# Scores one unit later and a mask written by ScalarE in a post-norm transformer with windowed attention

## The chip, the cores and the metric

The kernel runs on one core of a Trainium2 chip. Its engines work side by side: TensorE (PE) multiplies matrices and turns tiles, VectorE (DVE) and ScalarE (ACT) work on vectors, GpSimd (POOL) on vectors in SBUF alone, and SyncE (SP) issues the DMAs. Each runs its own instructions in the order in which they are written, and they wait for one another through semaphores. The metric is the device time of one execution in microseconds.

## The reference

The input is 8 sequences of 512 rows by 128 columns. One causal attention layer with 16 heads and a layer norm come first; then six layers of windowed attention and a gated feed-forward network; then a second layer norm.

```python
x = layernorm(x + causal_attention(x))
y = x
for i in range(6):
    q, k, v = heads(y @ Wqkv[i])
    q = rotary(l2norm(q) * q_scale[i])
    k = rotary(l2norm(k) * k_scale[i])
    sim = q @ k2.T * 8; sim = where(mask, -max, sim)
    y = softmax(sim) @ v2 @ Wo[i] + y
    xn = norm(y) * ln_g[i] + ln_b[i]
    a, gate = split(xn @ W1[i] + b1[i])
    y = a * gelu(gate) @ W2[i] + b2[i] + y
out = layernorm(x + y)
```

There are 16 heads of 64 columns and windows of 32 rows; a row sees its own window and the one before (`k2`, `v2`), as far as the mask lets it. Ahead of both halves of a layer, the second half of the columns is shifted down by one row.

## The kernel before

The first attention takes some 590 us and is not touched. The rest is one long written-out loop over **units**. A unit is 128 rows of a sequence and 8 of the 16 heads, so one layer of one sequence, an **iteration**, has 8 units (u0 to u7: four blocks of rows for the first half of the heads, four for the second), and 6 layers by 8 sequences make 48 iterations and 384 units. All data between layers stay in SBUF (`stream`).

Every engine has a function `step(n)` that is written out for n = 0, 1, 2, ...; in step n an engine works on several units at once: n (projection), m = n-1, m2 = n-2 and m3 = n-3. The order of an engine is just the order of the lines in its `step`. A unit passes through these stations:

- PE multiplies the rows by Wq and Wk into two PSUM banks `QK` (L1071) and by Wv into `VB` (L1085).
- ACT copies `QK` to `raw` (L531) and squares it into `sq` (L534).
- DVE sums the squares to `ss` (L750); POOL clamps them, `cl` (L411), and raises them to the power -0.5, `rn` (L414). DVE multiplies by the cosine table (L754), POOL by the sine table (L403, from `raw`), DVE adds the two (L766) and scales the sum by `rn` to `qkr` (L793).
- One step later PE turns k and q (L893); ACT copies them to `kT` (two copies, L553) and `qT` (L556).
- PE puts the mask into bank `SB_` (L1112: a matmul of the identity with a bf16 copy of the mask) and adds the scores to it with 32 narrow matmuls, shown as x32 (L1120).
- DVE takes the maximum (L774) and subtracts it (L778). One step later ACT takes the exponential, `pr` (L518), DVE sums it (L734) and inverts the sum (L737).
- PE turns `pr` into `QK[:, 0]` (L893), ACT copies it to `pT` (L561), PE multiplies by the values of the windows (PV, L1132, into `OB`). DVE scales the result, `on` (L786).
- Another step later PE turns `on` into the scores' bank `SB_` and ACT copies it to `oT` (L541).

The values go from ACT's copy `vn` (L567) through DMAs of SP (L334 to L339) into two window tensors, which PV reads two steps later.

Between these lines stand calls `ff(n, spot)`. They place the output projection (`out`, L1147), the norm and the feed-forward network of the iterations one and two back: `feeds(n)` names the iteration f and its step v, and a pair (v, spot) names the place. u0 carries v = 0 of one iteration and v = 8 of the one before it. In u4 that is the mean (L1192), the deviation (DVE, L826), its square (ACT, L582) and the variance (PE, L1196); in u5 `fv` (DVE, L830), `frs` (POOL, L396) and `fdg` (DVE, L835); in u6 `fxn` (DVE, L841), the gates (PE, L1140) and two Gelus (ACT, L575); in u7 the third Gelu and the up matmuls (L1144). In u7 ACT's exponential stands late, behind the third Gelu (`late`), so that ACT's function table changes twice in an iteration.

## Time and profile before

| what | value |
|---|---|
| three runs, median | 4403.42 us (4400.56 to 4405.06) |
| the profiled execution | 4403.34 us, span 4401.5 us |
| PE busy | 3960.1 us (90%) |
| DVE busy | 3645.0 us (83%) |
| POOL busy | 2834.1 us (64%) |
| ACT busy | 2739.8 us (62%) |
| mean granted TensorE clock | 0.973 |

The span is the time from the first to the last instruction. Matmuls overlap, and the end of each is modelled, so a matmul's start is firmer than its length: below, the distance from one start to the next is used. A row of the timeline holds the start, the duration, the engine, the line, the operation, what it writes and reads, and the count of merged instructions; in brackets the idle time of the engine ahead of it and what ended that.

### The profile page before, as it was taken

The numbers are of one execution on the slowest core, as the hardware profiler recorded it, in microseconds if no ns is written. First come the engines' busy times: TensorE is split into PE (matmuls) and PEld (weight loads), VectorE is DVE, ScalarE is ACT, GpSimd is POOL, SyncE is SP. The second block draws the span as 40 slices with busy tenths as digits, with TensorE's granted clock in tenths as the row PEclk, the third lists the DMA queues.
The fourth block names the chain that finished last, engine by engine and source line by source line (L and its number), as shares of the span: only waits on it lengthen the run. The fifth ranks groups of instructions, "written<-read, shape, count | busy, mean of one in ns | idle before, by whom it ended". The sixth has DMA issues, their size and how long they took to land.

```text
span 4401.5 us, 105367 instructions
## 1 busy us (share of the span) xinstructions
PE 3960.1 (90%) x39307; PEld 2385.4 (54%) x39307; DVE 3645.0 (83%) x4816; ACT 2739.8 (62%) x4410; POOL 2834.1 (64%) x1241
## 2 busy tenths in 40 slices
PE   7888779999999999999999999999999999999995
PEld 3444435555555555555555555555555555555553
DVE  5665668888888888888888888888888888888885
ACT  3444456666666666666666666666666666666663
POOL 1000068777777777777777777777777777777772
PEclk9998989999999999999999999999999999999997
DMA  2000012222222222222222222222222222222221
GB/s 61 6 2 5 0 35 55 55 52 55 69 64 56 53 54 53 74 58 53 55 53 61 69 58 54 53 55 69 65 53 54 55 52 72 58 55 53 52 55 35
DMA packets 282822, 224.97 MB, mean 51 GB/s; under 512 B 68343, under 2 KB 275829, under 8 KB 282357
## 3 DMA queue, kind: packets, MB, share of 16 engines
q1 hardware_dynamic: 282356, 218.70, 19.6%
q8 instruction: 301, 4.93, 0.5%
q14 instruction: 165, 1.34, 0.1%
HBM read 21.33 MB, written 2.10 MB: 5 GB/s over the span
## 4 chain that ended last, share of the span: by engine, by line
issue 54%; POOL 44%; PE 1%; ACT 1%; DVE 0%; POOLq 0%; DVEq 0%; ACTq 0%
POOL heads_qk L403 19%; POOL rn L414 13%; POOL cl L411 10%; POOL frs L396 1%; PE banks L1071 0%; POOLq L124 0%; PE banks L1120 0%; ACT heads_qk L534 0%; PE banks L1132 0%; ACT kT L553 0%; DVE heads_qk L754 0%; POOL tab L387 0%; DVE heads_qk L766 0%; ACT qT L556 0%; PE banks L1192 0%
## 5 line engine op out<-in xcount | busy, mean ns | idle before, releaser
L403 POOL TENSOR_TENSOR heads_qk<-heads_qk,tab 128x1024 f32<-128x1024 f32 x384 | 920.2, 2396 | 746.5 <-ACT heads_qk L531 746.5
L414 POOL TENSOR_TENSOR rn<-cl,neghalf 128x16 f32<-128x16 f32 x384 | 1362.1, 3547 | 32.0
L1071 PE MATMUL banks<-wqkv,stream 128*128 128x512 f32 x1536 | 739.9, 604 | 1.8 <-ACT stream L472 1.3
L518 ACT ACTIVATE pr<-sm 128x512 f32<-128x512 f32 x384 | 241.9, 630 | 717.9 <-DVE sm L778 717.4
L531 ACT ACTIVATE heads_qk<-banks 128x1024 f32<-128x1024 f32 x384 | 392.9, 1023 | 400.6 <-PE banks L1071 395.9
L750 DVE TENSOR_REDUCE ss<-heads_qk 128x16 f32<-128x1024 f32 x384 | 464.1, 1209 | 196.2 <-ACT heads_qk L534 194.9
L793 DVE TENSOR_TENSOR qkr<-heads_qk,rn 128x1024 f32<-128x1024 f32 x384 | 481.9, 1255 | 142.4 <-POOL rn L414 140.6
L553 ACT ACTIVATE kT<-banks 64x512 f32<-64x512 f32 x768 | 454.6, 592 | 153.1 <-PE banks L893 143.6
L754 DVE TENSOR_TENSOR heads_qk<-heads_qk,tab 128x1024 f32<-128x1024 f32 x384 | 537.2, 1399 | 0.0
L1120 PE MATMUL banks<-kT,qT 128*32 128x128 f32 x12288 | 431.8, 282 | 110.7 <-ACT qT L556 93.9
L1120 PEld LDWEIGHTS banks<-kT,qT 128*32 128x32 f32 x12288 | 334.5, 112 | 352.5 <-ACT kT L553 326.8
L411 POOL TENSOR_SCALAR cl<-ss 128x16 f32<-128x16 f32 x384 | 462.5, 1204 | 57.2 <-DVE ss L750 56.6
L893 PEld LDWEIGHTS banks<-ident,qkr 128*128 128x128 f32 x3072 | 358.3, 141 | 256.7 <-issue 214.4
L766 DVE TENSOR_TENSOR heads_qk<-heads_qk 128x1024 f32<-128x1024 f32 x384 | 468.9, 1221 | 10.9 <-POOL heads_qk L403 2.3
L1071 PEld LDWEIGHTS banks<-wqkv,stream 128*128 128x128 f32 x1536 | 280.7, 190 | 320.7 <-issue 319.0
L893 PE MATMUL banks<-ident,qkr 128*128 128x128 f32 x3072 | 409.0, 274 | 38.7 <-DVE qkr L793 19.4
L1132 PE MATMUL banks<-qv,pT 128*32 128x128 f32 x6144 | 417.2, 274 | 0.0
L1147 PE MATMUL banks<-oT,wo 128*128 128x512 f32 x768 | 406.9, 612 | 2.5 <-DVE fh L802 2.5
L1132 PE MATMUL banks<-p_vwin,pT 128*32 128x128 f32 x6144 | 407.4, 274 | 0.0
L1085 PE MATMUL banks<-wqkv,stream 128*128 128x512 f32 x768 | 394.0, 595 | 0.0
L534 ACT ACTIVATE heads_qk<-banks 128x1024 f32<-128x1024 f32 x384 | 391.1, 1019 | 0.0
L487 ACT ACTIVATE p_vwin<-banks 128x256 f32<-128x256 f32 (+3 forms) x512 | 199.8, 439 | 289.7 <-PE banks L963 287.4
(134 smaller groups left out, 7067.7 us busy)
## 6 DMA issues: line engine op xcount, KB each, us to landing
p_vwin<-vn SPq DMA_DIRECT2D x1536, 64.0 KB, 2.1
qv<-vn SPq DMA_DIRECT2D x768, 64.0 KB, 2.1
qv<-vn SPq DMA_DIRECT2D x1344, 32.0 KB, 1.9
wqkv<-in_L_ffn_Wqkv_dram SPq DMA_DIRECT2D x12, 768.0 KB, 5.0
wo<-in_L_ffn_Wo_dram SPq DMA_DIRECT2D x6, 512.0 KB, 4.2
xin<-in_L_attn_x_dram SPq DMA_DIRECT2D x8, 256.0 KB, 2.8
w<-in_L_ffn_W_dram SPq DMA_DIRECT2D x6, 341.0 KB, 3.5
out_dram<-y SPq DMA_DIRECT2D x4, 256.0 KB, 2.3
```

Source lines behind the costliest of these rows:

```text
L403: pool.tensor_tensor(qs_.rearrange("p (a h) d -> p a h d", a=2), raw.rearrange("p (a h) d -> p a h d", a=2), tab[:, l % 2, 2 * j + 1, :].r ...
L411: pool.tensor_scalar(cl[:], ss[:], 1e-24, None, ALU.max).then_inc(clamp_done, 1)
L414: pool.tensor_tensor(rn[:], cl[:], neghalf[:], ALU.pow).then_inc(rn_done, 1)
L553: nc.scalar.activation(kT[rows, :, r, PAD + mj * P:PAD + (mj + 1) * P], KB[rows, :].rearrange("p (h t) -> p h t", t=P), ACT.Copy).then_inc ...
L750: nc.vector.tensor_reduce(ss[:], sq, AX.X, ALU.add).then_inc(red_done, 1)
L754: nc.vector.tensor_tensor(qc.rearrange("p (a h) d -> p a h d", a=2), raw.rearrange("p (a h) d -> p a h d", a=2), tab[:, l % 2, 2 * j, :].r ...
L766: nc.vector.tensor_tensor(qc.rearrange("p h (t f) -> p h t f", t=2), qc.rearrange("p h (t f) -> p h t f", t=2), qs_.rearrange("p h (t f) - ...
L793: nc.vector.tensor_tensor(qkr[:], qc, rn[:].unsqueeze(2).broadcast_to([P, 2 * HH, D]), ALU.mult).then_inc(norm_done, 1)
L893: return nc.tensor.transpose(dst, src, ident[:])
L1071: last = nc.tensor.matmul(QK[:, i, :], stream[:, batch(b, at, P)], wqkv[:, i * INNER + hf * 512:i * INNER + hf * 512 + 512], start=True, s ...
L1120: last = nc.tensor.matmul(SB_[32 * w:32 * w + 32, h * P:(h + 1) * P].rearrange("p (r k) -> p r k", r=2), qT[:, h, 32 * w:32 * w + 32], kT[ ...
L1132: last = nc.tensor.matmul(OB[32 * w:32 * w + 32, h * P:(h + 1) * P].rearrange("p (r d) -> p r d", r=2), pT[:, h, 32 * w:32 * w + 32], v[:, ...
```

## The change

Five things are changed, in the `step` functions of PE, ACT and DVE and in the places of the feed-forward work.

1. The scores of a unit leave step n+1 and stand in step n+2, right behind the projection of that step. Maximum and subtraction follow them there, at the head of DVE's step; the exponential stands in the same step behind ACT's square; the sums of the probabilities stand behind the sum of squares.
2. The mask is no longer a matmul. ACT copies the f32 mask into the bank `SB_`, a step ahead, once the subtraction has read the scores before; the scores then add to it.
3. The result turns write to `OB`, no longer to `SB_`; PV then waits for ACT's copy of them.
4. The probabilities are turned ahead of k and q, in u7 behind them as the exponential is late there. ACT's copy of them moves in the same way. ACT's value copy stands behind the mask and the Gelus.
5. Feed-forward work moves to other spots; PE has a new one (3) behind the scores, which holds the third gate matmul. On DVE the call `ff(n, 1)` moves ahead of the cosine product.

Only the very first unit still has its mask from a matmul. Of DVE's step the order below shows what moves; the diff leaves it out.

```diff
@@ ACT, step @@
-                if 0 <= m2 < N and not late:
-                    exponential(m2)
                 if n < N:
...
                                          ACT.Square).then_inc(sq_done, 1)
+                ff(n, 0)
+                if 0 <= m2 < N:
+
+                    act.wait_ge(sub_done, m2 + 1)
+                    need(act, pt_done, m2)
+                    need(act, sum_done, m2)
+                    nc.scalar.activation(pr[:], sm[:], ACT.Exp).then_inc(exp_done, 1)
                 if 0 <= m3 < N:
...
-                                         SB_.rearrange("p (h t) -> p h t", t=P), ACT.Copy).then_inc(ot_copied, 1)
-                ff(n, 0)
-                if 0 <= m2 < N and late:
-                    exponential(m2)
+                                         OB.rearrange("p (h t) -> p h t", t=P), ACT.Copy).then_inc(ot_copied, 1)
+                if 0 <= m2 < N and not late:
+                    probabilities(m2)
                 if 0 <= m < N:
...
                     nc.scalar.activation(qT[:].rearrange("p h t -> p (h t)"), QK[:, 1, :], ACT.Copy).then_inc(qt_copied, 1)
-                if 0 <= m2 < N:
-
-                    act.wait_ge(pt_done, m2 + 1)
-                    need(act, pv_done, m2)
-                    nc.scalar.activation(pT[:].rearrange("p h t -> p (h t)"), QK[:, 0, :], ACT.Copy).then_inc(pt_copied, 1)
+                if 0 <= m2 < N and late:
+                    probabilities(m2)
                 ff(n, 1)
+                if 0 < m < N:
+
+                    act.wait_ge(sub_done, m)
+                    first = 0 if m % NT else 2 * WIN
+                    nc.scalar.activation(SB_.rearrange("p (h k) -> p h k", k=2 * WIN),
+                                         masks[:, first:first + 2 * WIN].unsqueeze(1).broadcast_to([P, HH, 2 * WIN]),
+                                         ACT.Copy).then_inc(mask_done, 1)
+                ff(n, 2)
                 if n < N:
...
                     nc.scalar.activation(vn[:, n % 3].rearrange("p r h d -> p (r h d)"), VB, ACT.Copy).then_inc(v_copied, 1)
-                ff(n, 2)
+
+            def probabilities(m2):
+                act.wait_ge(pt_done, m2 + 1)
+                need(act, pv_done, m2)
+                nc.scalar.activation(pT[:].rearrange("p h t -> p (h t)"), QK[:, 0, :], ACT.Copy).then_inc(pt_copied, 1)
@@ DVE, ff @@
+                    if (v, spot) == (7, 1):
+                        gated(f, 0, F1)
                     if (v, spot) == (7, 2):
-                        gated(f, 0, F1)
-                    if (v, spot) == (8, 0):
                         gated(f, 1, FB)
-                    if (v, spot) == (8, 2):
+                    if (v, spot) == (8, 1):
                         gated(f, 2, F1)
@@ PE, step @@
                     last.then_inc(proj_done, 1)
+                if 0 <= m2 < N:
+
...
+                    need(pe, mask_done, m2)
+                    pe.wait_ge(kt_copied, 2 * m2 + 2)
+                    pe.wait_ge(qt_copied, m2 + 1)
...
+                    last.then_inc(s_done, 1)
+                ff(n, 3)
                 if 0 <= m3 < N:

                     pe.wait_ge(o_done, m3 + 1)
-                    need(pe, sub_done, min(n - 1, N))
                     for h in range(HP):
-                        last = turn(SB_[:, h * P:(h + 1) * P], on[:, 2 * h:2 * h + 2, :].rearrange("p h d -> p (h d)"))
+                        last = turn(OB[:, h * P:(h + 1) * P], on[:, 2 * h:2 * h + 2, :].rearrange("p h d -> p (h d)"))
...
                 ff(n, 0)
+                pe.wait_ge(raw_done, min(n + 1, N))
+                pe.wait_ge(sq_done, min(n + 1, N))
+                if 0 <= m2 < N and not late:
+                    turn_probabilities(m2)
                 if 0 <= m < N:
...
                 ff(n, 1)
...
+                if 0 <= m2 < N and late:
+                    turn_probabilities(m2)
                 if 0 <= m2 < N:

                     pe.wait_ge(pt_copied, m2 + 1)
                     pe.wait_ge(vwin_in[m2 % 2], landed(m2))
-                    need(pe, o_done, m2)
+                    need(pe, ot_copied, m2)
...
@@ PE, ff @@
-                    if (v, spot) == (0, 0):
+                    if (v, spot) == (0, 1):
...
-                    if (v, spot) == (7, 0):
+                    if (v, spot) == (7, 3):
                         pe.wait_ge(gelu_done, f * NF + 1)
                         gate(f, 2, FB)
-                    if (v, spot) == (7, 1):
+                    if (v, spot) == (7, 0):
                         pe.wait_ge(gelu_done, f * NF + 2)
                         up(f, 0, F1)
-                    if (v, spot) == (7, 2):
+                    if (v, spot) == (7, 1):
                         pe.wait_ge(gelu_done, f * NF + 3)
                         up(f, 1, FB)
-                    if (v, spot) == (8, 1):
+                    if (v, spot) == (8, 0):
                         pe.wait_ge(h_done, f * NF + 1)
                         up(f, 2, F1)
...
                         down(f, 0)
+                    if (v, spot) == (9, 1):
                         down(f, 1)
-                    if (v, spot) == (9, 1):
+                    if (v, spot) == (9, 2):
                         down(f, 2)
```

The order of PE in a unit u3, from one projection to the first of the narrow PV matmuls, before. `on` are the results, `qkr` the normed q and k, `pr` the probabilities; L893 turns them.

```order
L1071 MATMUL banks<-wqkv,stream 128x512 x2
L893 MATMUL banks<-ident,on 128x128 x4
L1085 MATMUL banks<-wqkv,stream 128x512
L1147 MATMUL banks<-oT,wo 128x512
L893 MATMUL banks<-ident,qkr 128x128 x8
L893 MATMUL banks<-ident,pr 128x128 x4
L1147 MATMUL banks<-oT,wo 128x512
L1112 MATMUL banks<-maskb,identb 128x512
L1120 MATMUL banks<-kT,qT 32x128 x16
L1132 MATMUL banks<-qv,pT 32x128
```

The same place now (L902 turns, L1096 are the scores, L1139 is PV).

```order
L1081 MATMUL banks<-wqkv,stream 128x512 x2
L1096 MATMUL banks<-kT,qT 32x128 x16
L902 MATMUL banks<-ident,on 128x128 x4
L1111 MATMUL banks<-wqkv,stream 128x512
L1160 MATMUL banks<-oT,wo 128x512
L902 MATMUL banks<-ident,pr 128x128 x4
L902 MATMUL banks<-ident,qkr 128x128 x8
L1160 MATMUL banks<-oT,wo 128x512
L1139 MATMUL banks<-qv,pT 32x128
```

The mask row is gone, the scores stand behind the projection, and the turns of `pr` stand ahead of those of `qkr`.

The order of DVE in u3, one step from its head, before.

```order
L734 TENSOR_REDUCE lsum<-pr 128x8
L737 RECIPROCAL rl<-lsum 128x8
L750 TENSOR_REDUCE ss<-heads_qk 128x16
L754 TENSOR_TENSOR heads_qk<-heads_qk,tab 128x1024
L766 TENSOR_TENSOR heads_qk<-heads_qk 128x1024
L774 TENSOR_REDUCE mx<-banks 128x8
L778 TENSOR_TENSOR sm<-banks,mx 128x512
L786 TENSOR_TENSOR on<-banks,rl 128x512
L793 TENSOR_TENSOR qkr<-heads_qk,rn 128x1024
```

The same step now.

```order
L755 TENSOR_REDUCE mx<-banks 128x8
L759 TENSOR_TENSOR sm<-banks,mx 128x512
L766 TENSOR_REDUCE ss<-heads_qk 128x16
L742 TENSOR_REDUCE lsum<-pr 128x8
L745 RECIPROCAL rl<-lsum 128x8
L775 TENSOR_TENSOR heads_qk<-heads_qk,tab 128x1024
L786 TENSOR_TENSOR heads_qk<-heads_qk 128x1024
L796 TENSOR_TENSOR on<-banks,rl 128x512
L803 TENSOR_TENSOR qkr<-heads_qk,rn 128x1024
```

Maximum and subtraction moved from behind the add (L766 before) to the head, and the sums of the probabilities from the head to behind the sum of squares.

The order of ACT from the qT copy of u6 to that of u7, before: the Gelus (`fg`), the raw copy and the square (both `heads_qk<-banks`), the results, the third Gelu, the late exponential, kT.

```order
L556 ACTIVATE qT<-banks 128x512
L561 ACTIVATE pT<-banks 128x512
L567 ACTIVATE vn<-banks 128x512
L575 ACT_TABLE_LOAD
L575 ACTIVATE fg<-banks,be 128x512 x2
L531 ACTIVATE heads_qk<-banks 128x1024
L534 ACTIVATE heads_qk<-banks 128x1024
L541 ACTIVATE oT<-banks 128x4x128
L575 ACTIVATE fg<-banks,be 85x512
L518 ACT_TABLE_LOAD
L518 ACTIVATE pr<-sm 128x512
L553 ACTIVATE kT<-banks 64x4x128 x2
```

The same place now; `banks<-masks` is the mask.

```order
L555 ACTIVATE qT<-banks 128x512
L563 ACTIVATE banks<-masks 128x512
L583 ACT_TABLE_LOAD
L583 ACTIVATE fg<-banks,be 128x512 x2
L571 ACTIVATE vn<-banks 128x512
L524 ACTIVATE heads_qk<-banks 128x1024
L527 ACTIVATE heads_qk<-banks 128x1024
L583 ACTIVATE fg<-banks,be 85x512
L535 ACT_TABLE_LOAD
L535 ACTIVATE pr<-sm 128x512
L541 ACTIVATE oT<-banks 128x4x128
L552 ACTIVATE kT<-banks 64x4x128 x2
```

The mask stands between qT and the table load, the value copy behind the Gelus, and the result copy behind the exponential.

## Rows read from the trace of the kernel before

**Rows 1.** Stretches: from:to, length, busy time by engine (instructions), granted clock, DMA.

```profile
core 0: us, PE busy (x) PEld busy (x) DVE busy (x) ACT busy (x) POOL busy (x), PEclk, DMA share, GB/s
600.00:4300.00 3700.00, 3436.62 (x35324) 2119.85 (x35325) 3237.50 (x3964) 2433.91 (x3703) 2774.46 (x1197) 0.99 0.23 58
2061.86:2099.20 37.34, 37.08 (x374) 22.61 (x372) 33.43 (x41) 23.31 (x37) 28.43 (x12) 1.00 0.21 52
2099.20:2109.39 10.19, 8.63 (x99) 5.71 (x97) 9.13 (x13) 6.19 (x11) 7.61 (x4) 1.00 0.18 44
2109.39:2118.51 9.12, 7.82 (x91) 5.05 (x91) 7.65 (x11) 5.66 (x9) 6.94 (x4) 1.00 0.24 60
2118.51:2126.92 8.41, 8.35 (x92) 5.10 (x91) 8.15 (x11) 6.86 (x10) 6.12 (x4) 1.00 0.24 60
2126.92:2140.06 13.14, 11.15 (x97) 6.30 (x94) 9.55 (x12) 9.30 (x15) 8.68 (x4) 0.87 0.23 57
2361.50:2373.16 11.66, 9.59 (x98) 5.68 (x95) 9.49 (x12) 9.32 (x15) 8.68 (x4) 1.00 0.20 50
```

**Rows 2.** Timeline of PE in u3.

```profile
2089.86 1.88 PE L1071 MATMUL banks<-wqkv,stream 128*128 128x512 f32 x4
2091.58 0.60 PE L893 MATMUL banks<-ident,on 128*128 128x128 f32 x4
...
2093.74 1.04 PE L893 MATMUL banks<-ident,qkr 128*128 128x128 f32 x8
...
2095.91 0.38 PE L1112 MATMUL banks<-maskb,identb 128*128 128x512 bf16 x1
2096.35 1.08 PE L1120 MATMUL banks<-kT,qT 128*32 128x128 f32 x32
2097.22 0.27 PE L1132 MATMUL banks<-qv,pT 128*32 128x128 f32 x1
...
2098.24 1.12 PE L1147 MATMUL banks<-oT,wo 128*128 128x512 f32 x2
```

**Rows 3.** Timeline of PE: the scores of u4, the probability turns of u7.

```profile
2106.59 1.08 PE L1120 MATMUL banks<-kT,qT 128*32 128x128 f32 x32 [0.92 <-ACT qT L556]
...
2133.93 0.70 PE L893 MATMUL banks<-ident,pr 128*128 128x128 f32 x4 [1.99 <-ACT pr L518]
```

**Rows 4.** Timeline of DVE and ACT behind the scores of u3.

```profile
2097.51 0.68 DVE L774 TENSOR_REDUCE mx<-banks 128x8 f32<-128x512 f32 x1
...
2098.95 0.63 ACT L518 ACTIVATE pr<-sm 128x512 f32<-128x512 f32 x1 [1.76 <-DVE sm L778]
```

**Rows 5.** Timeline of ACT in u4.

```profile
2104.61 1.21 ACT L553 ACTIVATE kT<-banks 64x512 f32<-64x512 f32 x2 [1.07 <-PE banks L893]
2105.85 0.60 ACT L556 ACTIVATE qT<-banks 128x512 f32<-128x512 f32 x1
...
2106.90 0.63 ACT L582 ACTIVATE fsq<-fd 128x512 f32<-128x512 f32 x1
```

**Rows 6.** Timeline of DVE in u6.

```profile
2120.66 0.74 DVE L841 SCALAR_TENSOR_TENSOR fxn<-fd,lng,banks 128x512 f32<-128x512 f32 x1
```

**Rows 7.** Timeline of ACT from u6 to u7.

```profile
2125.89 1.28 ACT L575 ACT_TABLE_LOAD   x1
...
2128.94 1.02 ACT L531 ACTIVATE heads_qk<-banks 128x1024 f32<-128x1024 f32 x1 [0.49 <-PE banks L1071]
```

**Rows 8.** Timeline of DVE and POOL in u3 and u4.

```profile
2096.36 1.23 DVE L766 TENSOR_TENSOR heads_qk<-heads_qk 128x1024 f32<-128x1024 f32 x1
2096.52 3.86 POOL L414 TENSOR_TENSOR rn<-cl,neghalf 128x16 f32<-128x16 f32 x1
...
2105.10 1.15 POOL L411 TENSOR_SCALAR cl<-ss 128x16 f32<-128x16 f32 x1 [0.53 <-DVE ss L750]
2106.34 2.93 POOL L414 TENSOR_TENSOR rn<-cl,neghalf 128x16 f32<-128x16 f32 x1
2106.78 1.22 DVE L766 TENSOR_TENSOR heads_qk<-heads_qk 128x1024 f32<-128x1024 f32 x1
```

79 lines of the change are left out of this document (34 added, 45 removed).

## Prediction

> **What bounds the kernel now.** I read first the table of stretches: the whole unit loop, then one iteration cut at the start of each unit's projection [rows 1]. The loop takes 3700 of the 4401.5 us; TensorE is busy 3436.6 of them, VectorE 3237.5, GpSimd 2774.5, ScalarE 2433.9. So TensorE is the bound, VectorE is close behind, and only idle TensorE time or work taken off TensorE can pay. I name the eight units of an iteration u0 to u7. u0 to u3 take 37.34 us together (9.34 each) with TensorE busy 37.08: no gap is left there. u4 and u5 take 10.19 and 9.12 with TensorE busy 8.63 and 7.82: 1.56 and 1.30 idle. u6 is dense at 8.41. u7 takes 13.14 in an iteration whose granted clock was 0.87 there, and 11.66 in one where it was 1.00. So a fall of the clock to its lower level (1.2 GHz) costs 1.48. The loop's mean of 0.99 (0.985 to 0.995, that is 18 to 56 us of clock lost) against 0.13 x 13.14 = 1.7 lost in such a u7 puts these falls at 11 to 32 of 48 iterations; the granted clock read iteration by iteration gives 27.
>
> The timeline of TensorE in the dense unit u3 gives the pitches, start to start [rows 2]: projection 1.72; from there to the q and k turns 2.16 (result turns 0.44, value projection 0.86, one feed-forward matmul 0.86); twelve turns and one feed-forward matmul 2.17 (1.31 and 0.86); mask 0.44; scores 0.87; weighted values (PV) 1.02; a wide matmul behind them 0.96. Two waits say what holds TensorE elsewhere: in u4 the scores stand 0.92 for the copy of qT, in u7 the turn of the probabilities stands 1.99 for ScalarE's exponential [rows 3]. The copy ends at 2106.45 and the scores start at 2106.59, so a ScalarE result reaches TensorE in 0.14. In u3 the same copy is just in time, so the mask matmul there partly fills time that TensorE would wait anyway.
>
> **Part by part, from the start of a unit's projection (0).** Scores now stand at 1.72. Their maximum starts 1.16 after them (2096.35 to 2097.51), at 2.88, and the exponential 1.44 later, takes 0.63 [rows 4] and reaches TensorE at **5.09**. This chain is new in every unit: before, a whole row of work lay between subtraction and turn. What TensorE has in front of the turn is 1.72 + 0.87 + 2.16 = 4.75, or 4.99 if each change between narrow and wide matmuls costs what [rows 2] shows around PV (1.02 against 0.87 and 0.96 against 0.86, together 0.25). So the chain ends last by 0.1 to 0.3 where a feed-forward matmul stands ahead of the turn, by about 1 where none does. What is queued behind that wait is all the rest of TensorE's unit.
>
> u0 to u3: behind 5.09 come 2.17, PV 1.02 and a wide matmul 0.96: **9.24** against 9.34. Four units save 0.38. The mask's 0.44 on TensorE goes (384 x 0.44 = 169 us of busy time), but the wait for the exponential takes most of it back. The wait for qT that released the scores falls away: they come a unit later, and qT is copied 2.36 after kT begins [rows 5], well before.
>
> u4: its turns start at 5.09. The probability copy starts at 5.09 + 0.64, the kT copies 0.49 behind it, and qT 1.24 behind those [rows 5], so the square of the deviations (L582) starts at 5.09 + 2.86 = 7.95, ends at 8.58 and releases the variance matmuls at 8.72. They take 0.92 (2108.47 to the next projection at 2109.39): **9.64** against 10.19, 0.55 saved. Here PV was done at 7.5, so TensorE stands 1.2.
>
> u5: no feed-forward work stands ahead of the turn; PV starts at 5.09 + 1.37 when the copy is in, and 1.02 + 0.96 follow: **8.44** against 9.12, 0.68 saved.
>
> u6: VectorE needs about 8.05 in u5 (7.65 busy [rows 1], some 0.4 between dependent steps) from 2.88 on, so it ends 2.5 into u6, and the 0.74 of L841 [rows 6] stands ahead of the maximum now: that starts at 3.15, not 2.88. TensorE: 5.36 + 2.17 + 1.02 = **8.55** against 8.41, 0.14 lost.
>
> u7: ScalarE now writes the mask, loads the Gelu table, runs two Gelus and copies the values before u7's raw copy. qT ends at 5.36 + 2.96 = 8.32. The trace has no ScalarE write of SBUF into PSUM; the nearest rows, 128x512 copies, take 0.60 [rows 5], and I take 0.50 start to start (bounds 0.4 and 1.0). Table and Gelus took 2.56 (2125.89 to the 0.49 idle before 2128.94 [rows 7]), the value copy adds 0.5. The raw copy starts at about 11.8, which is 3.2 into u7, where it was 2.02. From the raw copy to the turn that waited for the exponential went 4.99 (2128.94 to 2133.93), so some 4.9 to its end [rows 3, 7]; the result copy of 0.48 now stands behind it, so the exponential ends at 7.65. Then results, kT, qT and probabilities are copied (0.48 + 1.24 + 0.49 + 0.59), which with the 0.14 lets PV start at 10.55: **11.55** against 11.66. Gains 0.11: one Gelu, up matmul and turn are now covered, but TensorE still stands about 2.2 before PV.
>
> The other engines. VectorE's order is changed, not its work: 33.43 busy in u0 to u3 [rows 1], less three feed-forward steps of some 0.74, the time of L841 [rows 6], is 7.8 a unit. From 2.88 it ends at about 10.7, or 1.45 into the next unit, 1.4 before its next maximum. In u2 and u4 two such steps (the adds to the stream) stand ahead of the maximum, and they just fit. GpSimd gains: rn took 3.86 where VectorE's add was running at its start (2096.36 to 2097.59) and 2.93 where the add began 0.44 behind it [rows 8]. So the add, which reads two tensors from SBUF, holds rn back until it ends. In the new order the sums of the probabilities, with one input, follow the square sums, so rn can start clear of cos and add, and ends at about 8.9, ahead of need (qkr stands at 9.5). That is cover, not gain. The Trainium skill (SBUF — State Buffer, section "Who interferes with whom") says that a VectorE instruction with two SBUF inputs and a GpSimd instruction that reads SBUF exclude each other, and the second blocks until the first is done; the 3.86 agrees. DMAs: no transfer is added; the value windows are issued behind a copy that ends some 0.5 us later in the unit and are needed two units, some 18 us, on. They cost nothing.
>
> **The sum.** 0.38 + 0.55 + 0.68 - 0.14 + 0.11 = 1.58 an iteration. 47 iterations have feed-forward work beside them: 74 us. The profiled execution took 4403.34 (span 4401.5), 0.1 below the median of the runs: 4329. The idle stretch of u7 grows from 1.99 to 2.2, so falls of the clock may become as many as 48: 0 to 21 x 1.48 = 31 more. I take 13: **4342**.
>
> **Rivals.** (a) *The exponential's chain is longer.* Each 0.2 on it falls into all eight units, since it ends last in them: 8 x 0.2 x 47 = 75, which gives 4404. For it: seven hand-overs between engines, each read from one row. Against: the same hand-overs stand before and after. (b) *The clock falls in u4 too; this one ends slower.* In u4, 1.2 of waiting lies beside 0.92 of one-column matmuls, 2.1 together, like the 1.99 of u7 after which the clock fell in about half the iterations. If it fell in u4 and u7 of every iteration: 4329 + 31 + 47 x 1.48 = 4430; in half of the u4, 4377. It decides when one-column matmuls do as little for the clock as idling. Against: before, u4 had 0.92 of waiting and 0.92 of these, with scores and PV between, at a clock of 1.00 [rows 1]. (c) *GpSimd ends last.* cl took 1.15 in u4 [rows 8]; if it still does, rn starts 6.75 into the unit, inside cos, is held to about 7.3 and ends at 10.2; qkr then ends 2.2 into the next unit, and with the two adds u2 and u4 lose 0.67 each: 63 us, 4405. Against: cos stands right behind the square sums on VectorE before, so it ran beside each cl, and a part of the 1.15 may be the same holding. (d) *rn holds VectorE for its whole length.* cos could then start only at 8.8, qkr would end 3.8 into the next unit, and seven units lose 0.9: about 4640. Against: the add that began inside rn took 1.22, its usual time [rows 8]. The Trainium skill (SBUF — State Buffer, "Who interferes with whom") has this rule: whoever issues first keeps the shared ports for the whole instruction. (e) *The fall in u7 goes.* If the wait moves off the point where the clock falls: 27 x 1.48 = 40 less than 4329, 4289. (f) *The change does not do what it says:* if scores waited for the mask. The mask is written 8.8 into a unit, the next scores stand at 1.72 of the next, so 1.3 or more lie between; this is left in (a).
>
> **How the numbers follow.** Forecast 0.53; (a) 0.16; (b) 0.12; (c) 0.05; (d) 0.02; (e) 0.12. A measurement of this kernel can tell about 0.2% (8.8 us) from no change. Faster: forecast, (e), half of (b) and a small part of (a): 0.73. Same: most of (a) and some of (c): 0.12. Slower: the rest, 0.15. The range runs from (e), 4285, to (a) and (c), 4405; what lies outside is (b) in full, (d) and the far ends.
>
> **What would show it.** After the change: u0 to u3 at 9.2 to 9.3 each, with a wait of 0.1 to 0.3 for the exponential; u4 near 9.6 with TensorE waiting for the square; u5 near 8.4; u7 near 11.6 or 13 by the clock, waiting for the probability copy; rn near 2.93 in most units; the lower clock in u7 alone. It is wrong if u0 to u3 pass 9.4, if the lower clock shows in u4, or if the maximum waits for VectorE's own queue in many units.

## The result and the profile after

The changed kernel takes 4375.86 us (median of 8 runs, 4364.52 to 4390.27) against 4398.85 for the kernel before on the same chips (8 runs): 0.9953 of it, 95% interval 0.9933 to 0.9973. It is faster, as forecast, but by 23 us where 61 were forecast. The profiled execution took 4369.52 (span 4367.7).

The page of the changed kernel, parts 1, 4 and 5 (in 5: line, engine, operation, tiles, count; then busy time and mean ns of one; then idle time ahead and its releaser):

```profile
PE 3983.9 (91%) x38924; PEld 2262.2 (52%) x38924; DVE 3544.8 (81%) x4816; ACT 2926.6 (67%) x4793; POOL 2276.2 (52%) x1241
PE 62%; issue 20%; ACT 13%; DVE 2%; POOL 1%; SPq 1%; DMA 0%; ACTq 0%; POOLq 0%; DVEq 0%
L755 DVE TENSOR_REDUCE mx<-banks 128x8 f32<-128x512 f32 x384 | 265.0, 690 | 428.5 <-PE banks L1096 428.5
```

TensorE is busy in 91% of the span, and the chain that ended last runs over it (62%) and ScalarE (13%). VectorE stands idle ahead of the maximum, for the scores, in 331 of the 384 units (428.5 us, no other releaser); in u6 VectorE's own queue ends last, and the maximum starts 1.21 behind the scores, not 1.15. The chain from the scores to the turn of the probabilities lies inside one unit. One iteration without a fall of the clock, cut at each projection as in [rows 1]:

```profile
core 0: us, PE busy (x) PEld busy (x) DVE busy (x) ACT busy (x) POOL busy (x), PEclk, DMA share, GB/s
2120.32:2129.88 9.56, 9.56 (x97) 5.35 (x94) 8.22 (x11) 6.32 (x10) 5.54 (x3) 1.00 0.21 51
2129.88:2139.32 9.44, 9.44 (x93) 5.31 (x92) 8.04 (x11) 6.32 (x10) 5.54 (x3) 1.00 0.23 57
2139.32:2148.78 9.46, 9.46 (x94) 5.32 (x93) 8.82 (x12) 6.32 (x10) 5.54 (x3) 1.00 0.23 58
2148.78:2158.22 9.44, 9.44 (x93) 5.31 (x92) 7.39 (x10) 6.33 (x10) 5.54 (x3) 1.00 0.22 56
2158.22:2167.87 9.65, 8.62 (x97) 5.47 (x96) 8.89 (x12) 6.80 (x11) 5.53 (x3) 1.00 0.20 49
2167.87:2176.54 8.67, 7.83 (x90) 4.72 (x90) 7.08 (x11) 5.78 (x11) 6.28 (x4) 1.00 0.26 63
2176.54:2185.08 8.54, 8.50 (x92) 4.84 (x91) 8.44 (x11) 6.22 (x11) 5.44 (x4) 1.00 0.25 61
2185.08:2196.38 11.30, 9.35 (x96) 5.37 (x92) 8.92 (x12) 11.14 (x17) 6.95 (x4) 1.00 0.19 49
```

The unit lengths, as medians of the distance between projection starts over the iterations (u7 of before: 11.66, where the clock didn't fall), against the forecast:

| | u0 | u1 | u2 | u3 | u4 | u5 | u6 | u7 | sum |
|---|---|---|---|---|---|---|---|---|---|
| before | 9.34 | 9.23 | 9.44 | 9.33 | 10.19 | 9.12 | 8.41 | 11.66 | 76.72 |
| forecast | 9.24 | 9.24 | 9.24 | 9.24 | 9.64 | 8.44 | 8.55 | 11.55 | 75.14 |
| after | 9.55 | 9.45 | 9.45 | 9.45 | 9.64 | 8.67 | 8.54 | 11.31 | 76.06 |

So u4, u6 and u7 came as forecast or better. u0 to u3 and u5 didn't: 0.94 and 0.23 longer than forecast. The iteration gained 0.66, not 1.58. From the first to the last projection of the loop (47 iterations and seven units) the time went from 3719.5 to 3693.3. Of the difference of 26.2, 48 x 0.66 less u7's last 0.35 is 31.3 gained, and 5.1 was given back in what lies over the undisturbed iterations (falls of the clock, waits for weights at the start of a layer): 48.6 before, 53.7 after. The rest of the difference of the profiled runs lies ahead of the loop, in work that the change doesn't touch: the first projection starts at 585.6 before and 577.3 after.

The timeline of TensorE in the dense unit u3 of the changed kernel (start us, us, engine line, tiles, count):

```profile
2148.78 1.88 PE L1081 MATMUL banks<-wqkv,stream 128*128 128x512 f32 x4
2150.59 1.08 PE L1096 MATMUL banks<-kT,qT 128*32 128x128 f32 x32
2151.60 0.65 PE L902 MATMUL banks<-ident,on 128*128 128x128 f32 x4
...
2153.96 0.63 PE L902 MATMUL banks<-ident,pr 128*128 128x128 f32 x4
2154.42 1.04 PE L902 MATMUL banks<-ident,qkr 128*128 128x128 f32 x8
2155.30 1.02 PE L1160 MATMUL banks<-oT,wo 128*128 128x512 f32 x2
2156.25 0.30 PE L1139 MATMUL banks<-qv,pT 128*32 128x128 f32 x1
...
2157.26 1.13 PE L1160 MATMUL banks<-oT,wo 128*128 128x512 f32 x2
```

The unit now goes between wide matmuls (tile 128\*128) and narrow ones (128\*32) four times: into and out of the scores, and into and out of PV. Before, scores and PV stood side by side and it did so twice [rows 2]. Projection to scores takes 1.81 (2148.78 to 2150.59), not 1.72; scores to result turns 1.01, not 0.87; the feed-forward matmul ahead of PV 0.95, not 0.86. The weight loads show where this comes from (same columns; PEld is the loading of weights; idle time ahead in brackets):

```profile
2150.59 0.81 PEld L1096 LDWEIGHTS banks<-kT,qT 128*32 128x32 f32 x32 [0.76 <-issue]
2151.60 0.42 PEld L902 LDWEIGHTS banks<-ident,on 128*128 128x128 f32 x4 [0.20 <-issue]
...
2156.25 0.11 PEld L1139 LDWEIGHTS banks<-qv,pT 128*32 128x32 f32 x1 [0.76 <-issue]
2157.26 0.30 PEld L1160 LDWEIGHTS banks<-oT,wo 128*128 128x128 f32 x2 [0.20 <-issue]
2157.80 0.19 PEld L1081 LDWEIGHTS banks<-wqkv,stream 128*128 128x128 f32 x1 [0.24 <-issue]
```

Behind a wide matmul the first narrow load stands 0.76 after the load before it, no other engine is named as its releaser, and it starts together with its own matmul (2150.59 and 2156.25). A wide load behind a wide matmul stands 0.24 after the load before it and starts 0.42 ahead of its own matmul (2157.80, for the projection at 2158.22). So in these rows the next weights are loaded ahead of time only where the shape stays.

And the chain beside it, on VectorE and ScalarE:

```profile
2151.74 0.69 DVE L755 TENSOR_REDUCE mx<-banks 128x8 f32<-128x512 f32 x1 [1.95 <-PE banks L1096]
2152.46 0.69 DVE L759 TENSOR_TENSOR sm<-banks,mx 128x512 f32<-128x512 f32 x1
```
```profile
2153.18 0.63 ACT L535 ACTIVATE pr<-sm 128x512 f32<-128x512 f32 x1 [0.55 <-DVE sm L759]
```

Scores to maximum 1.15, maximum to exponential 1.44, exponential to turn 0.78: the three steps of the forecast to 0.01 each. The turn stands at 5.18 into the unit, not 5.09, only because the scores begin at 1.81.

### The profile page after: what moved, and what is told of

It reads as the page before. It is cut to its first block, busy times and chain, and to the rows that moved or that the text cites. A ratio compares the mean times of both kernels' runs of the same rounds, so it can differ in the third digit from the quotient of the medians.

```text
span 4367.7 us, 104611 instructions
## 1 busy us (share of the span) xinstructions
PE 3983.9 (91%) x38924; PEld 2262.2 (52%) x38924; DVE 3544.8 (81%) x4816; ACT 2926.6 (67%) x4793; POOL 2276.2 (52%) x1241
## 3 DMA queue, kind: packets, MB, share of 16 engines
q14 instruction: 167, 1.37, 0.1%
## 4 chain that ended last, share of the span: by engine, by line
PE 62%; issue 20%; ACT 13%; DVE 2%; POOL 1%; SPq 1%; DMA 0%; ACTq 0%; POOLq 0%; DVEq 0%
PE banks L1081 14%; PE banks L902 13%; PE banks L1096 8%; PE banks L1160 8%; PE banks L1139 6%; PE banks L1111 5%; PE banks L1166 3%; ACT fg L583 2%; ACT kT L552 2%; ACT qT L555 1%; ACT L535 1%; ACT L583 1%; PE banks L1209 1%; PE banks L1213 1%; ACT pr L535 1%
## 5 line engine op out<-in xcount | busy, mean ns | idle before, releaser
L404 POOL TENSOR_TENSOR heads_qk<-heads_qk,tab 128x1024 f32<-128x1024 f32 x384 | 904.4, 2355 | 1222.0 <-ACT heads_qk L524 1221.9
L415 POOL TENSOR_TENSOR rn<-cl,neghalf 128x16 f32<-128x16 f32 x384 | 1177.1, 3065 | 32.0 <-POOL cl L412 0.2
L1081 PE MATMUL banks<-wqkv,stream 128*128 128x512 f32 x1536 | 762.9, 620 | 8.0 <-ACT qT L555 6.2
L755 DVE TENSOR_REDUCE mx<-banks 128x8 f32<-128x512 f32 x384 | 265.0, 690 | 428.5 <-PE banks L1096 428.5
L1139 PE MATMUL banks<-qv,pT 128*32 128x128 f32 x6144 | 412.5, 276 | 91.8 <-ACT pT L576 91.8
L766 DVE TENSOR_REDUCE ss<-heads_qk 128x16 f32<-128x1024 f32 x384 | 464.5, 1210 | 33.6 <-ACT heads_qk L527 33.6
L1096 PEld LDWEIGHTS banks<-kT,qT 128*32 128x32 f32 x12288 | 322.0, 112 | 307.8 <-issue 306.1
L786 DVE TENSOR_TENSOR heads_qk<-heads_qk 128x1024 f32<-128x1024 f32 x384 | 468.5, 1220 | 13.8 <-POOL heads_qk L404 2.3
L775 DVE TENSOR_TENSOR heads_qk<-heads_qk,tab 128x1024 f32<-128x1024 f32 x384 | 466.6, 1215 | 0.5 <-issue 0.5
L1139 PEld LDWEIGHTS banks<-qv,pT 128*32 128x32 f32 x6144 | 309.4, 109 | 298.7 <-issue 178.1
L1096 PE MATMUL banks<-kT,qT 128*32 128x128 f32 x12288 | 429.0, 282 | 0.0
L1139 PE MATMUL banks<-p_vwin,pT 128*32 128x128 f32 x6144 | 412.5, 276 | 0.0
L902 PE MATMUL banks<-ident,qkr 128*128 128x128 f32 x3072 | 399.0, 273 | 9.4 <-DVE qkr L803 9.4
L1111 PE MATMUL banks<-wqkv,stream 128*128 128x512 f32 x768 | 394.1, 595 | 0.0
```

The source lines that it names most:

```text
L404: pool.tensor_tensor(qs_.rearrange("p (a h) d -> p a h d", a=2), raw.rearrange("p (a h) d -> p a h d", a=2), tab[:, l % 2, 2 * j + 1, :].r ...
L415: pool.tensor_tensor(rn[:], cl[:], neghalf[:], ALU.pow).then_inc(rn_done, 1)
L775: nc.vector.tensor_tensor(qc.rearrange("p (a h) d -> p a h d", a=2), raw.rearrange("p (a h) d -> p a h d", a=2), tab[:, l % 2, 2 * j, :].r ...
L786: nc.vector.tensor_tensor(qc.rearrange("p h (t f) -> p h t f", t=2), qc.rearrange("p h (t f) -> p h t f", t=2), qs_.rearrange("p h (t f) - ...
L902: return nc.tensor.transpose(dst, src, ident[:])
L1081: last = nc.tensor.matmul(QK[:, i, :], stream[:, batch(b, at, P)], wqkv[:, i * INNER + hf * 512:i * INNER + hf * 512 + 512], start=True, s ...
```

## Theories

*T1.* Two things take the gain of u0 to u3 back: a second narrow stretch in each unit, which costs TensorE about 0.3, and the chain of the exponential, which ends last by 0.1 to 0.2. *T2.* The mask isn't worth 0.44 on TensorE, since it stood in a wait for qT. *T3.* The new orders of ScalarE and of the feed-forward's down matmuls cost something by themselves. *T4.* The clock: it falls as often as before, 25 times in the loop, but not in the same place. The single runs below are one execution each (those of the changed kernel lie 26 us apart), so what they tell is read from the unit lengths. Their first projection starts anywhere from 576.5 to 585.7, in work that no edit touches.

## Experiments

**The mask back on TensorE.** In the changed order, the mask is written by a matmul between projection and scores, and ScalarE's write goes.

```diff
-                if 0 < m < N:
...
-                    nc.scalar.activation(SB_.rearrange("p (h k) -> p h k", k=2 * WIN),
...
-                    need(pe, mask_done, m2)
+                    need(pe, sub_done, m2)
...
+                    nc.tensor.matmul(SB_.rearrange("p (h k) -> p h k", k=2 * WIN), identb[:],
```

> The changed kernel with one part undone: the mask is again a TensorE matmul (0.44 start to start before), now between projection and scores; ScalarE no longer writes it. Theory A (the dense units u0 to u3 rose from 9.34 to 9.45 because TensorE now changes between wide and narrow matmuls four times a unit where it was two, and because the exponential's chain ends last): the mask lies on that chain, so u0 to u3 go from 9.45 to about 9.9, u5 from 8.67 to about 9.1, the kernel is slower than the changed one by some 0.4 x 8 x 47 = 150 us. Rival B (ScalarE's write of the mask into PSUM slows TensorE or the ScalarE chain, and eats what the mask gave): u0 to u3 stay at 9.45 or fall.

It took 4437.06. Every dense unit is 0.21 or 0.22 longer (u3 9.67), half of the 0.4 that I expected; u7 is 0.49 shorter. Its timeline of TensorE in u3:

```profile
2174.28 1.88 PE L1074 MATMUL banks<-wqkv,stream 128*128 128x512 f32 x4
2175.99 0.38 PE L1081 MATMUL banks<-maskb,identb 128*128 128x512 bf16 x1
2176.30 1.08 PE L1089 MATMUL banks<-kT,qT 128*32 128x128 f32 x32
```

Projection to scores is 2.02 with the mask, 1.81 without: the mask is worth 0.21 (projection to mask takes 1.71, as the mask is wide too). From mask to scores goes 0.31 here, with qT long there; the 0.44 of [rows 2] held a wait for qT of 0.13. And on ScalarE the mask costs u7 0.49, as it stands ahead of the Gelus. Its loop is 68 us longer: 47 of them are the unit lengths, and 21 lie over them, since u5 has 36 falls (10.53 long) against 15.

**ScalarE's mask alone, in the old order.** The kernel before, with the mask written by ScalarE (the result turns move to the bank of PV for that).

```diff
+                if 0 < m < N:
+                    act.wait_ge(sub_done, m)
...
-                    nc.tensor.matmul(SB_.rearrange("p (h k) -> p h k", k=2 * WIN), identb[:],
...
+                    need(pe, mask_done, m)
```

> The kernel before with one part of the change alone: ScalarE writes the mask (at the head of its step, in its idle time ahead of the raw copy), the result turns go to the other bank, and the scores keep their old place, next to PV. Theory A: the mask matmul cost TensorE little, as the scores behind it wait for the copy of qT anyway (in u3 they start 0.14 after it), so u0 to u3 stay at 9.3 to 9.4, u4 and u5 at 10.2 and 9.1, and the time is that of before within 0.5%. Rival D (the mask's 0.44 start to start was all on TensorE's path): u0 to u3 fall to 8.9, u4 and u5 stay, about 4 x 0.44 x 47 = 83 us faster.

4396.39 against 4393.97 for the kernel before beside it; all eight units as before to 0.01 (u7 11.67 where the clock didn't fall). The waits of TensorE between 600 and 4200 us (engine, line, what it waited for: total us, times, longest), first the kernel before, then this one:

```profile
PE banks L1120 <- ACT qT L556: 90.2, 99, 0.9
```
```profile
PE banks L1126 <- ACT qT L563: 182.6, 349, 1.1
```

383 masks less on TensorE, and 92 us more waiting for qT, in 349 units where it was 99: the mask alone gives nothing, because the copy of qT comes when the mask would have ended. Only with the scores a unit later is the mask worth its 0.21. T2 holds.

**The maximum off the chain.** The subtraction takes the maximum of the previous unit, so the exponential no longer waits for this unit's maximum.

```diff
-                    dve.wait_ge(max_done, m2 + 1)
+                    if m2 == 0:
+                        maximum()
+                    dve.wait_ge(max_done, max(m2, 1))
...
+                    if m2 > 0:
+                        dve.wait_ge(sub_done, m2 + 1)
+                        maximum()
```

> The changed kernel with the maximum taken off the chain from scores to exponential: the subtraction uses the maximum of the unit before (so the shift inside the softmax is another), and the maximum is taken behind it. The same instructions on every engine, 0.72 less in the chain. Theory A: TensorE is ready for the probability turns at about 5.04 from the projection's start and the chain ends at 5.18, so u0 to u3 fall only to about 9.3, while u5, where TensorE has nothing to do ahead of the turn, falls by 0.7 from 8.67. Rival C (the chain alone is why u0 to u3 missed 9.24, and the changes between wide and narrow cost nothing): they fall to 9.1 or below.

4304.22. u1 to u3 9.27, u5 8.01, u4 9.47. Two stretches, u1 and u5:

```profile
2107.21:2116.48 9.27, 9.27 (x93) 5.40 (x92) 8.05 (x12) 6.21 (x10) 5.54 (x3) 1.00 0.24 58
...
2144.49:2152.50 8.01, 7.83 (x91) 4.75 (x90) 6.62 (x10) 5.68 (x11) 5.62 (x4) 1.00 0.28 69
```

So the chain ended last by 0.18 in the dense units and by 0.66 in u5, where no feed-forward matmul stands ahead of the turn. With it gone a dense unit still takes 9.27, where the forecast's pitches without any wait give 4.75 + 4.15 = 8.90. The 0.37 between them is on TensorE itself, with no wait named in these units: T1 holds, in both parts.

**One narrow stretch more.** PV is cut in half around the feed-forward matmul behind it, in u0 to u5; the matmuls are the same ones.

```diff
+                    cut = 2 if u < 6 and n < N else HP
                     for h in range(HP):
+                        if h == cut:
+                            ff(n, 2)
```

> The changed kernel with the 32 narrow PV matmuls of u0 to u5 cut in two halves of 16, with the feed-forward matmul that stood behind them in between. No instruction is added or taken away; TensorE has one more narrow stretch, so two more changes between wide and narrow, behind the exponential's chain. Theory A: u0 to u3 grow by 0.25 to 0.31, from 9.45 to about 9.7, u4 and u5 by 0.1 to 0.3, u6 and u7 by nothing. Rival C: u0 to u5 stay within 0.05.

4585.28, with 67 falls of the clock in the loop. Where the clock didn't fall, u1 takes 9.78 and u3 9.79: 0.33 and 0.34 more. u0 and u5 take 0.23 and 0.25 more, u2 0.71 and u4 1.00. A u1 of it:

```profile
2618.21 1.98 PE L1081 MATMUL banks<-wqkv,stream 128*128 128x512 f32 x4
2620.12 1.08 PE L1096 MATMUL banks<-kT,qT 128*32 128x128 f32 x32
...
2626.36 1.13 PE L1170 MATMUL banks<-fh,w 85*128 85x512 f32 x2
...
2627.79 0.27 PE L1142 MATMUL banks<-p_vwin,pT 128*32 128x128 f32 x1
2627.99 0.70 PE L1081 MATMUL banks<-wqkv,stream 128*128 128x512 f32 x1
```

No wait is named in this stretch. The projection, now behind a narrow matmul, needs 1.91 to the scores where it needed 1.81, and PV with its feed-forward matmul 0.2 more. One narrow stretch more costs 0.33 in such a unit, so T1's first part holds. In u2 and u4 I was wrong, as waits come on top: PV ends later, so VectorE's scaling of its result and the two adds to the stream end later too; in u2 the maximum then starts 1.53 behind the scores, and TensorE waits 0.36 for the exponential. In u4 the matmul put between the halves is the variance, so half of PV stands behind the wait for the square (1.47). Of the 216 us that the loop is longer, 140 are the units and 76 lie over them.

**The down matmuls as before.** Their three positions in the last feed-forward unit go back to the old ones.

```diff
-                    if (v, spot) == (9, 1):
                         down(f, 1)
-                    if (v, spot) == (9, 2):
+                    if (v, spot) == (9, 1):
                         down(f, 2)
```

> The changed kernel with one part undone: the three down matmuls stand again one spot earlier (two ahead of the turns of u1, the third behind them), so the load of the next layer's first feed-forward weights, which waits for the last of them, starts about 2 us earlier. Theory: the five waits for that load in u2, 8.4 us together (1.4 to 2.2 each), go back to about 0.9 each, and the two iterations of 82 to 84 us go to about 79; some 10 us in all, u1 itself stays at 9.45. Rival: the waits stay, as the load is late for another reason.

4404.60. I had expected shorter waits for the weights of the next layer, and that was wrong: they grew from 8.4 to 11.5 us. u1 fell from 9.45 to 9.17, but u2 rose from 9.45 to 9.93. VectorE at the head of u2:

```profile
2162.67 0.74 DVE L860 SCALAR_TENSOR_TENSOR stream<-banks,b,stream 64x512 f32<-64x512 f32 x1
2163.44 0.76 DVE L862 SCALAR_TENSOR_TENSOR stream<-banks,b,stream 64x512 f32<-64x512 f32 x1
2164.23 0.69 DVE L755 TENSOR_REDUCE mx<-banks 128x8 f32<-128x512 f32 x1
```

Both adds to the stream stand ahead of the maximum, as in the changed kernel, but they start later: u1 now ends with PV, and they stand behind the scaling of its result. The maximum starts 1.52 behind the scores (2162.71), not 1.15. So the change's later down matmuls are a part that pays, 0.2 an iteration, and T3 falls for them.

**Three single moves on ScalarE.** First, the square of the feed-forward's deviations (L590) between the copies of kT and qT, not behind qT:

```diff
+                    ff(n, 1)
                     act.wait_ge(qt_done, m + 1)
...
-                ff(n, 1)
```

> The changed kernel with ScalarE's square of the deviations in u4 put between the kT and the qT copies, where it stood behind qT. Theory A: the variance matmuls wait for it, so u4 goes from 9.64 to about 9.1; TensorE's idle stretch ahead of them goes from 1.03 to about 0.5, and with it the falls of the clock at the head of u5 (15 of 47 iterations in the changed kernel, some 1.4 us each) become rare: u5's mean goes from 9.15 to near its 8.67. Some 25 us from u4 and 20 from the clock, 45 in all. Rival: u4 is held by the qT copy instead, so it falls by 0.1 at most, and the clock goes on falling.

4328.15. u4 9.16, no falls in u5, 13 in the loop instead of 25 (12 of them now in u0). The end of u4, the changed kernel and then this one, then two stretches of the changed kernel, u4 and the u5 behind it, in an iteration where the clock fell:

```profile
2166.96 1.05 PE L1209 MATMUL banks<-mean_w,fsq 128*128 128x1 f32 x8 [1.03 <-ACT fsq L590]
```
```profile
2147.24 1.05 PE L1211 MATMUL banks<-mean_w,fsq 128*128 128x1 f32 x8 [0.55 <-ACT fsq L592]
```
```profile
2080.84:2090.49 9.65, 8.61 (x97) 5.47 (x96) 8.89 (x12) 6.80 (x11) 5.54 (x3) 1.00 0.20 49
2090.49:2100.48 9.99, 9.40 (x91) 5.55 (x91) 7.08 (x11) 5.79 (x11) 6.28 (x4) 0.83 0.22 54
```

The clock falls to its lower level at the head of u5, behind 1.04 of waiting and the one-column variance matmuls (0.91), in 15 iterations; with 0.55 of waiting ahead of the same matmuls it never did there. So T4 holds, and u5's falls go when this one wait gets shorter. Of the 41 us that the loop gains, 22 are u4 itself and 19 lie over the units.

Second, the copy of the values ahead of the mask:

```diff
+                if n < N:
...
+                    nc.scalar.activation(vn[:, n % 3].rearrange("p r h d -> p (r h d)"), VB, ACT.Copy).then_inc(v_copied, 1)
                 if 0 < m < N:
```

> The changed kernel with ScalarE's value copy ahead of the mask and the Gelus, where it stood behind them. Theory A: SyncE issues the value windows of u1 behind that copy, and the load of the next layer's first feed-forward weights behind those, so the copy's place sets the five waits for that load in u2 (8.4 us together in the changed kernel, 4.6 before): they go back to 5 or 6 us. All units of other iterations stay within 0.05. Rival: the waits follow the down matmuls or the DMA itself and stay at 8 or more.

4370.14, no unit changed. TensorE waits 5.4 us for the weights of a layer, in five waits, where the changed kernel waits 8.4. So the longer waits at the start of a layer (4.6 before) came from the value copy behind the mask: the value windows are issued behind it, and the weights behind those. 3 us in all; the total can't tell that.

Third, the mask in the middle of the unit, right behind the copy of the results:

```diff
+                if 0 < m < N and not late:
+
+                    act.wait_ge(sub_done, m)
...
+                                         ACT.Copy).then_inc(mask_done, 1)
                 if 0 <= m2 < N and not late:
```

> The changed kernel with ScalarE's mask put between the result copy and the probability copy, where ScalarE stands idle 0.32 in a dense unit (u7 keeps it where it was). Theory A: the mask no longer delays the Gelus of u6, so u7 goes from 11.31 to about 10.85, as it did with the mask on TensorE (10.82); u0 to u6 change by less than 0.1, since ScalarE's copies move by no more than 0.1. About 20 us less. Rival: the mask delays the probability and k copies by its whole 0.5, and u4 and u5 grow by 0.4.

4344.65. u7 10.89 (0.42 less), since the mask no longer stands ahead of the Gelus; u4 9.73 (0.09 more), since the square now ends later. TensorE's wait for the probability copy in u7 is 1.6 at most, not 2.0, and no fall is left in u0. T3 holds for ScalarE: where the mask stands is worth 0.4, and the place that the change gave it was a dear one.

**All three together, and with the maximum off the chain.**

> The changed kernel with three moves on ScalarE together: its squaring for the key norms stands between its two copies of the projection, the copy of the values stands ahead of the mask, and the mask stands in the middle of the unit (not in the unit whose second half of the feed-forward is late). Theory A, the gains of the single moves add up since each lies in another unit: u4 9.2 (the squaring), u7 10.9 (the mask out of the way of the Gelus), the others as in the changed kernel, an iteration without clock falls 75.2 to 75.3 against 76.06, which is 36 to 40 us over 47 iterations; with the wait of u4 halved the clock no longer falls at the head of u5, and about 10 falls less are 10 to 15 us more: 4310 to 4330, 0.980 to 0.985 of the kernel before. Rival B, the falls of the clock only move to another unit (20 or more remain, in u7 or u0): 4335 to 4350. Rival C, the middle mask or the earlier value copy takes the time back on ScalarE, so that u0 to u3 exceed 9.6: above 4360.

What the expectation calls the squaring for the key norms is the square of the feed-forward's deviations. 4293.17 (5 runs, 4289.51 to 4301.89) against 4397.15: 0.9764, interval 0.9739 to 0.9789, below the range I gave. u0 to u3 of one iteration together, then u4, u5 and u7:

```profile
2167.81:2205.71 37.90, 37.90 (x372) 21.29 (x369) 32.46 (x41) 24.83 (x40) 22.15 (x12) 1.00 0.22 55
2205.71:2214.95 9.24, 8.61 (x97) 5.47 (x96) 8.48 (x11) 6.69 (x11) 5.54 (x3) 1.00 0.21 51
2214.95:2223.63 8.68, 7.83 (x91) 4.69 (x91) 7.49 (x12) 6.22 (x11) 6.28 (x4) 1.00 0.25 62
...
2232.17:2243.06 10.89, 9.35 (x97) 5.38 (x93) 9.01 (x12) 10.70 (x16) 5.86 (x4) 1.00 0.20 50
```

The iteration takes 75.25, as forecast. What I had too small is the clock: 2 falls in the loop, not some 15. The early square ended those of u5 and the mask in the middle those of u0, and I had counted the first alone.

> As the kernel with three moves, and the maximum is taken off the chain: the exponential's shift is the previous unit's maximum, so the result of the subtraction is shifted by another number and the probabilities are the same after their division by their sums as long as nothing overflows. Theory A, the chain of scores, maximum and exponential ended last by about 0.18 us in u0 to u4 and by more in u5, whatever ScalarE's order: u0 to u3 9.27, u4 about 9.0 to 9.2, u5 8.0, u7 10.9, an iteration about 73.7 without falls, 70 to 75 us below the kernel with three moves alone: 4235 to 4260. Rival B, with the chain gone TensorE waits next for the squaring or for the value copy, which are the same in both: u0 to u3 stay above 9.4 and the gain is under 30 us: above 4290. Rival C, the shorter units let the clock fall more often behind u4 or u7 (over 25 falls): 4260 to 4290.

4207.53 (5 runs, 4204.35 to 4218.53): 0.957 of the kernel before, interval 0.9545 to 0.9596; again below the range. u0 to u3 37.19 together, u4 8.98, u5 8.00, u7 10.90, iteration 73.57 and 2 falls. It beats both kernels, with the one condition that the shift by another unit's maximum must not overflow; the one with three moves has no such condition.

The loop's time in two parts, the undisturbed iteration and what lies over 48 of them (less the last u7):

| | iteration | over it | falls in the loop |
|---|---|---|---|
| before | 76.72 | 48.6 | 25 (u7 24) |
| changed | 76.06 | 53.7 | 25 (u5 15, u0 7) |
| mask on TensorE | 77.03 | 74.7 | 40 (u5 36) |
| maximum off the chain | 74.45 | 59.0 | 26 (u7 13, u5 6) |
| down matmuls as before | 76.26 | 71.2 | 35 (u5 21, u0 9) |
| square early | 75.60 | 34.5 | 13 (u0 12) |
| mask in the middle | 75.75 | 37.7 | 18 (u5 16) |
| three moves | 75.25 | 13.8 | 2 |
| three moves, maximum off | 73.57 | 11.5 | 2 |

Of the 78.4 that the three moves save in the loop against the changed kernel, half (39.9) lies over the undisturbed iterations: 3 us are waits for weights, and nearly all the rest is the clock.

## Why the prediction was right or wrong

**The step that failed** is "u0 to u3: behind 5.09 come 2.17, PV 1.02 and a wide matmul 0.96: 9.24". I read the pitches from a unit with two changes of shape [rows 2] and used them for one with four; I did price the changes ("together 0.25"), but only ahead of the turn, where I let the exponential cover them. One of them moves the chain itself: the scores start at 1.81 (0.09), and so the turn at 5.18. The other stands behind the turn: feed-forward to PV 0.95 (0.09, and 0.03 more in the turns), so 4.27 follow, not 4.15. 5.18 + 4.27 is 9.45, which is what u1 to u3 measure; u0 has 0.10 more, since its projection stands behind narrow matmuls and the scores start at 1.92. The same step failed in u5: the scores start at 1.89, so the turn at 5.26, and PV stands 1.44 behind it, not 1.37. (0.08 of the 1.89 was there before, where the projection of u5 took 1.80; I had used u3's.)

0.94 in four units and 0.23 in u5 are, less 0.25 that u6 and u7 gave beyond the forecast, the 0.92 missing; over 47 iterations 43 us. The clock and the weights took 5 where I had allowed 13 for the clock, which gives some of it back: the loop gained 26 us, the medians 23, instead of 61. Rival (b) gave 4377 for falls in half of the u4, which lies 1 us from the measurement; that is chance, as the falls did not grow in number and the 43 us are missing in units without one.

The balance of a dense unit by the experiments: mask -0.21, wait for qT -0.13, second narrow stretch +0.33, chain +0.18, together +0.17 on 9.33, 0.05 over the 9.45 measured. So the second narrow stretch eats the mask's whole gain. The Trainium skill (TensorEngine Tiling (Array Packing), section "Key Properties") says it in a line: "Mode switching requires drain: Changing tiling mode (not just tile) drains the TensorE". The narrow weight loads that start only with their own matmul, and the 0.33 of the split PV, agree. By that rule the forecast should have looked for what stands beside each narrow stretch.

**"The mask's 0.44 on TensorE goes"**: wrong in size. It was worth 0.21; I had noted that it partly fills a wait for qT, and still took the start-to-start time as its price. Since I let the chain take it back, it didn't enter the sum. ScalarE's write of the mask took 0.60, 0.52 start to start, where I took 0.50.

**The chain**: each hand-over came as forecast, so (a) fell. "The chain ends last by 0.1 to 0.3": 0.18; in u5 "by about 1": 0.66. That qT is copied "2.36 after kT begins" was misread: in [rows 5] it starts 1.24 behind kT and ends 1.84 behind it. Nothing hung on it; no wait of TensorE for the mask (f) or for qT ahead of the scores is left.

**u4**: 9.64 forecast and measured, waiting for the square as said, though 1.03 and not 1.2. The 0.09 by which the turn was late was made up between the square and the variance (0.68 start to start, not 0.77). **u6**: 8.55 and 8.54, but this is luck. VectorE's last step holds the maximum to 3.02, not 3.15, so the turn stands at 5.23, not 5.36; the second narrow stretch took 0.12 of it back (3.31 from there to the end, not 3.19). **u7**: 0.24 better than forecast; the raw copy came 3.11 into it, forecast 3.2, the copies behind the exponential took 2.73, not 2.90, and PV waits for the copy of the probabilities as forecast. The 3.2 was a slip in adding, as its terms give 8.32 + 0.50 + 2.56 + 0.50 = 11.88, or 3.33 into u7; without the slip u7 would have been forecast 0.1 longer and missed by more.

**GpSimd and VectorE**: neither bounds, as forecast. GpSimd's cl and rn and VectorE's cos and add in u3, now:

```profile
2154.37 0.25 POOL L412 TENSOR_SCALAR cl<-ss 128x16 f32<-128x16 f32 x1 [0.22 <-DVE ss L766]
2154.70 2.93 POOL L415 TENSOR_TENSOR rn<-cl,neghalf 128x16 f32<-128x16 f32 x1
```
```profile
2155.03 1.21 DVE L775 TENSOR_TENSOR heads_qk<-heads_qk,tab 128x1024 f32<-128x1024 f32 x1
2156.27 1.22 DVE L786 TENSOR_TENSOR heads_qk<-heads_qk 128x1024 f32<-128x1024 f32 x1
```

cos and cl in u3, before:

```profile
2094.89 1.44 DVE L754 TENSOR_TENSOR heads_qk<-heads_qk,tab 128x1024 f32<-128x1024 f32 x1
2095.20 1.23 POOL L411 TENSOR_SCALAR cl<-ss 128x16 f32<-128x16 f32 x1
```

cl takes 0.25 where it took 1.15 to 1.24; before, it began inside cos and ended 0.10 behind it (2096.43 and 2096.33). rn takes 2.93 in 335 of 384 units, where it mostly took 3.86. Rivals (c) and (d) fell: 0.9 of cl's 1.15 wasn't its own work, and cos and add ran inside rn at 1.21 and 1.22, the length of a cos that stands alone. "VectorE's order is changed, not its work" missed something: VectorE's busy time fell from 3645.0 to 3544.8 us, and 71 of that is cos. Before, cos began in 289 of 384 units while GpSimd's sine product still ran, and took 1.44 there (median), 1.22 elsewhere; now it begins behind it in all units. The Trainium skill (SBUF — State Buffer, section "Who interferes with whom") has the rule of exclusion behind this. The short cl and the short cos agree; its "for the whole instruction", which it writes of VectorE's 2-port modes and which I carried over in (d), isn't what rn and the two VectorE steps inside it show here.

**The clock.** I took 13 us for more falls in u7 and gave (b) 0.12 and (e) 0.12. Both came, in part: u7 lost its falls (24, not the 27 that I had counted), though its wait of TensorE for ScalarE is as long (87.9 us in 45 iterations, up to 2.0, against 81.4); 7 fell right behind it in u0, and 15 at the head of u5, behind u4's wait and one-column matmuls, which is (b)'s mechanism. The sum stayed 25. So (b) and (e) nearly cancelled, and I had treated them as separate cases. **DMAs "cost nothing"**: 3 to 4 us at the starts of layers.

My own sign, "it is wrong if u0 to u3 pass 9.4", is what happened.

What stays open: why the clock falls in 15 of the iterations behind u4 and not in the others. Over the kernels here the same wait of 1.03 ahead of the variance is followed by 6 (maximum off the chain) to 36 falls (mask on TensorE) in u5, and a wait of 0.55 to 0.63 by none, in three kernels. No run varies the one-column matmuls, so their part is not shown. Open is also why u7's idle time of the same length is followed by fewer falls than before; with 1.6 or less of it u0 has none, in four kernels.

## What to carry to other kernels

Before moving a stretch of narrow matmuls (tiles of 128\*32), look at what shape stands on either side of it: one more narrow stretch among wide ones cost TensorE 0.33 here, more than the 0.21 of the matmul that the change took away. Price an instruction by the time that the next one starts without it, not by its distance to the next, when a wait lies in that distance. And look at where the clock falls and at what TensorE waits for just ahead of it: taking half a microsecond out of one such wait gave the loop 41 us, more than the whole change, and nearly half of that because the clock stopped falling behind it.

## What the hardware showed that I had not expected

A wait of 1.04 together with 0.91 of one-column matmuls was followed by the lower clock in 15 of 47 iterations, the next unit taking 9.95 to 10.31 instead of 8.67; a wait of 0.55 with the same matmuls never was. A ScalarE write of 128x512 from SBUF into a bank took 0.60, like a copy the other way. VectorE's cos and add, with two SBUF inputs each, started inside GpSimd's rn without either getting longer, while cl, which takes 0.25 here, took 1.15 or more beside cos in the old order. And one more narrow stretch between wide matmuls cost 0.33 with the same matmuls and no wait named.
